# Building the band of a grouped 1-D convolution by shifted copies instead of selection matmuls, with x loaded phase by phase

## The chip, the cores and the metric

The kernel runs on all 8 cores of one Trainium2 chip, each core with 8 of the 64 batch entries and nothing exchanged between cores. The metric is the device time of the slowest core in microseconds. Before the change it is 135.36 us, the median of three runs (135.11 to 135.78).

## The reference, cut to what matters

Two layers, each `x = x + ffn(cond(x))`, on x of 64 x 64 x 1024 float32:

```python
# layer 0, cond: grouped convolution, 9 taps, 4 groups of 16 channels, plus context and bias
out = conv_general_dilated(x, weight, padding=[(4, 4)], feature_group_count=4)
out = out + einsum('nd,od->no', c, c_weight)[:, :, None] + bias[None, :, None]
# layer 0, ffn: base product, and top-2 of 8 experts with rank-16 factors
base = x @ W_base.T + b_base                    # 1024 x 1024
w = top-2 softmax weights of x @ W_router.T
lora_out = einsum('ter,eor,te->to', einsum('td,erd->ter', x, lora_A), lora_B, w) * 2
# layer 1, cond: a small MLP of the conditioning gives attention over 8 kernels of 64 x 64,
# mixed per batch entry; layer 1, ffn: as layer 0 with a threshold gate in place of top-2
```

The change touches the convolution of layer 0 and what stands around it at the start of the program.

## The kernel before, in words

**Precision.** Each float32 operand is split into a high and a low float16 part, and each product is three matmuls: high x high, high x low, low x high (`SPLITS`).

**Tiles.** A core's 8 x 64 rows are four tiles (t = 0 to 3) of 128 rows: 2 batch entries of 64 channels. There are eight steps n: n = 0 to 3 are the tiles in layer 0, n = 4 to 7 those in layer 1. A step fills `mix` (the convolution, or the mixing of channels in layer 1), DVE's `lift` adds the context (L601), ACT's `high` (L439) and DVE's `input_low` (L616) split it, and TensorE multiplies it with the weights, in eight chunks k of 128 rows, into `acc` (1024 columns, two matmuls of 512) and `gat` (136 columns: gate and low-rank factors). `turn` and `experts` add the experts' part.

**The convolution.** x_conv holds x padded, with the position split into a block and a phase of 8. Partition 8c + q of `xc` holds channel c of a group and phase q, for 8 pairs of batch entry and group, 129 blocks each. `split_x` gives `xp`, the high part by ACT (L431), the low part by DVE (L583) or, for tile 1, POOL (L324). A matmul takes 128 positions of `xp` for all 16 channels and 8 phases, and the `band`: 128 rows by 16 x 64 columns, in which row (c, q) holds the taps of channel c shifted by q. Two windows of 8 columns are added up. conv(n) is 48 matmuls of 128 columns (L957), half of them per batch entry e.

**The band before.** `pair` gets the taps by two DMAs (channels once with 6 zeros ahead, once with 7), DVE splits them into `pairs` (L776, and the helper `low`, L573), POOL makes a selection matrix `sel` (L329 to L335), and `spread_band` (L994) multiplies: 16 matmuls, four shifts for each of two windows and two parts, into `acc[0]` and `gat`. ACT (L509) and DVE (L784) copy the result into `band`. conv(0) follows. conv(1) writes `mix` as conv(0) does, so it waits for `lift(0)`.

**The first products.** The weights of layer 0 come in eight pieces of 580 KB and one of 512 KB, through a ring of six staging buffers; each is split by ACT (`split_high`, L424) and DVE (`split_low`, L573). SP issues the loads in order: taps, the two halves of tile 0 of x, tile 1, pieces 0 to 8, tile 2, and so on. TensorE meets the pieces with an order written by hand: `first(n, k, i)` is chunk k of tile n with product i, each with its waits (i = 1 needs the low part of the weights, the others the high part; i = 2 needs the low part of the input). Before, 33 such steps come first: all of tile 0 and three chunks of tile 1. Then follow the other chunks of tile 1, gate part first.

**POOL in the middle.** POOL's queue issues the accumulating loads of the two output biases (`bias0`, L387, `bias1`, L407) and the copies that put both batch entries' rows of x1 and of the mixed kernels side by side (`stack_x1`, L394, `stack_mixed`, L402: tables `aggh` and `aggl`). Layer 1's `fill` at n = 4 waits for them.

Of the kernel before, what the change touches and what calls it, by code (L numbers as in the profile page):

```python
# [6 lines left out]
F16 = mybir.dt.float16  # L7
# [58 lines left out]
def adaln_ffn(nc, x, x_conv, cond_t, conv_w, w_l0, lora_b0, b_l0, mlp_w, mlp_b2, kern, bias_k,  # L66
# [5 lines left out]
    with ExitStack() as ctx:  # L72
# [12 lines left out]
        pairs = sb("pairs", [P, 2, SPAN, CH], F16)  # L85
        sel = sb("sel", [P, P + PH - 2], F16)
# [96 lines left out]
        s_sel0 = sem("s_sel0")  # L183
        s_sel = sem("s_sel")
        s_pad = [sem(f"s_pad{i}") for i in range(2)]
        s_pair_h = sem("s_pair_h")
        s_pair_l = sem("s_pair_l")
        s_band_mm = sem("s_band_mm")
# [16 lines left out]

        s_band_h = sem("s_band_h")
# [113 lines left out]
        def _(pool):  # L320
            def split_x(t, e):
# [7 lines left out]
            nc.gpsimd.memset(sel[:, :], 0.0).then_inc(s_sel0, 1)  # L329
            pool.wait_ge(s_sel0, 1)  # L330
            nc.gpsimd.affine_select(out=sel[0:2 * CG, :], in_=sel[0:2 * CG, :], compare_op=ALU.not_equal, fill=1.0,
                                    base=PH - 2, pattern=[[-1, P + PH - 2]], channel_multiplier=PH)\
                .then_inc(s_sel0, 1)
            pool.wait_ge(s_sel0, 2)
            nc.gpsimd.affine_select(out=sel[0:2 * CG, :], in_=sel[0:2 * CG, :], compare_op=ALU.not_equal, fill=1.0,  # L335
                                    base=PH - 1 - PH * CG, pattern=[[-1, P + PH - 2]], channel_multiplier=PH)\
                .then_inc(s_sel, 1)
            nc.gpsimd.memset(pairs[2 * CG:4 * CG, :, :, :], 0.0).then_inc(s_pad[0], 1)
            pool.wait_ge(s_pad[0], 1)
# [65 lines left out]
            def bias1(t):  # L405
                stack_x1(t)
                pool.dma_start(res[:, t, :], b_l1.partition_broadcast(P), accum_op=ALU.add).then_inc(s_x1b[t], 16)  # L407
# [3 lines left out]

            for t in range(2, TILES):
                bias1(t - 2)
                if t == 2:
                    stack_mixed()
                bias0(t)
            for t in range(2, TILES):
                bias1(t)

        @block.scalar  # L420
        def _(act):
# [85 lines left out]
            def band_high(b):  # L507
                act.wait_ge(s_band_mm, b + 1)
                nc.scalar.activation(band[:, 0, PH * b:PH * (b + 1), :],  # L509
                                     acc[0][:, b * HALF:(b + 1) * HALF].rearrange("p (q o) -> p q o", q=PH), ACT.Copy)\  # L510
                    .then_inc(s_band_h, 1)
# [27 lines left out]
            high(2)  # L539
            expert_high(1)  # L540
            split_high(shared_extra[0])
# [28 lines left out]
        def _(dve):  # L570
# [16 lines left out]
            def lift(n, halves=(0, 1)):  # L587
# [9 lines left out]
                for h in halves:  # L597
                    dve.wait_ge(s_fill, 2 * n + h + 1)
                    part = mix[:, h * HALF:(h + 1) * HALF]
# [173 lines left out]
            def pair_high():  # L773
                for i in range(2):
                    dve.wait_ge(s_pair[i], 16)
                nc.vector.tensor_scalar(pairs[0:2 * CG, 0, :, :], pair[:, :, :], S_CONV, None, ALU.mult).then_inc(s_pair_h, 1)  # L776

            def pair_low():
                dve.wait_ge(s_pair_h, 1)
                low(pairs[0:2 * CG, 1, :, :], pair[:, :, :], pairs[0:2 * CG, 0, :, :], S_CONV, s_pair_l)  # L780

            def band_low(b):
                dve.wait_ge(s_band_mm, 2 + b + 1)
                nc.vector.tensor_copy(band[:, 1, PH * b:PH * (b + 1), :],  # L784
                                      gat[b][:, :].rearrange("p (q o) -> p q o", q=PH)).then_inc(s_band_l, 1)

            def side_bias():

                dve.wait_ge(s_cond, 16)
                nc.vector.tensor_scalar(fsc[:, :], fside, S_CONV, None, ALU.mult).then_inc(s_fsc, 1)  # L790

            def context():

                dve.wait_ge(s_ctx_mm, 1)
                dve.wait_ge(s_fsc, 1)
                nc.vector.scalar_tensor_tensor(  # L796
                    out=ctxb[:, :, :], in0=acc[1][:, 0:NB * CH].rearrange("p (b o) -> p b o", b=NB), scalar=S_CONV,
                    in1=fsc[:, :].unsqueeze(1).broadcast_to([P, NB, CH]), op0=ALU.mult, op1=ALU.add)\
# [26 lines left out]
            split_x(2, 0)  # L825
            split_x(2, 1)
            attention_logits()
            expert_low(0)
# [3 lines left out]
            lift(2)  # L832
            input_low(2)
            expert_low(1)
# [46 lines left out]
        def _(pe):  # L881
# [55 lines left out]
            def conv(n, halves=(0, 1)):  # L937

                for e in halves:
                    if n:  # L940
                        pe.wait_ge(s_lift, 2 * (n - 1) + e + 1)
                    for i, (a, b) in enumerate(SPLITS):
# [6 lines left out]
                        if n == 3 and i == 0 and e == 0:  # L949
                            pe.wait_ge(s_mlp_act, 5)  # L950
                        for win in range(2):
                            if n == 0:
                                pe.wait_ge((s_band_h, s_band_l)[b], win + 1)
                            for g in range(e * GROUPS, (e + 1) * GROUPS):

                                c0 = (g % GROUPS) * CG
                                m = nc.tensor.matmul(mix[:, g * P:(g + 1) * P], xp[:, n % 2, g, a, win:win + P],  # L957
# [25 lines left out]
            def spread_band(part):  # L983

                pe.wait_ge(s_sel, 1)
                pe.wait_ge(s_pad[0], 1)
                pe.wait_ge(s_pad[1], 1)
                pe.wait_ge((s_pair_h, s_pair_l)[part], 1)
                for b in range(2):
                    dst = gat[b][:, :] if part else acc[0][:, b * HALF:(b + 1) * HALF]  # L990
                    for i, r in enumerate((3, 2, 1, 0) if b == 0 else (0, 1, 2, 3)):
                        j0 = PH - 2 - 2 * r
                        first_j, last_j = max(j0, PH * b), min(j0 + SPAN, PH * (b + 1))
                        m = nc.tensor.matmul(dst[:, (first_j - PH * b) * CH:(last_j - PH * b) * CH], sel[:, j0:j0 + P],  # L994
                                             pairs[:, part, first_j - j0:last_j - j0, :].rearrange("p j o -> p (j o)"),
                                             start=(i == 0), stop=(i == 3))
                    m.then_inc(s_band_mm, 1)

            def context():

                pe.wait_ge(s_ones, 1)
                for i, (part, there) in enumerate(((cprodh, s_cprodh), (cprodl, s_cprodl))):
                    pe.wait_ge(there, 1)
                    m = nc.tensor.matmul(acc[1][:, 0:NB * CH], onesh[:, :], part[:, :, :].rearrange("p b o -> p (b o)"),
# [49 lines left out]
            warm_up(5)  # L1054
            spread_band(0)
            spread_band(1)
# [5 lines left out]
            for n, k, i in ((0, 0, 0), (0, 0, 2), (0, 1, 0), (0, 0, 1), (0, 1, 2)):  # L1062
                first(n, k, i)
            pe.wait_ge(s_ctx, 1)
            for n, k, i in ((1, 0, 0), (1, 0, 1), (0, 1, 1), (0, 2, 0), (1, 1, 0), (0, 2, 2), (1, 1, 1), (0, 2, 1),
                            (0, 3, 0), (1, 2, 0), (0, 3, 2), (0, 3, 1), (0, 4, 0)):
                first(n, k, i)
            hidden_mm0()
            for n, k, i in ((0, 4, 2), (1, 0, 2), (0, 4, 1), (0, 5, 0), (0, 5, 2), (0, 5, 1), (0, 6, 0), (0, 6, 2)):
                first(n, k, i)  # L1070
            hidden_mm1()
            for n, k, i in ((1, 1, 2), (0, 6, 1), (0, 7, 0), (1, 2, 1), (0, 7, 1), (0, 7, 2), (1, 2, 2)):
                first(n, k, i)
            late = range(3, KT)
# [3 lines left out]
            chunk(1, 3, gate=False)  # L1078
            turn(0)
            chunk(1, 4, gate=False)  # L1080
            experts(0)
            conv(2)
            chunk(1, 5, gate=False)
# [102 lines left out]
```

## Time and profile before

| | us |
|---|---|
| median of 3 runs | 135.36 |
| the profiled execution | 135.68 |
| its span, slowest core | 133.9 |
| spans of all cores | 132.4 to 133.9 |
| busy: PE | 129.0 |
| busy: DVE | 91.2 |
| busy: ACT | 50.6 |
| busy: POOL | 36.5 |

The span goes from the first to the last instruction of a core; the time of the execution has some 1.8 us around it. PE is TensorE's matmuls, PEld its weight loads, which run beside them. L numbers are lines of the kernel. A share of busy time is an average over stages; what limits a stage is read from the waits in it. A DMA wait in the brackets of a timeline row gives how long the engine stood idle before the row, and for what.

### The profile page before, as it was taken

What the parts mean: (1) busy time and instruction counts of PE and PEld (TensorE: products, weight loads), DVE (VectorE), ACT (ScalarE), POOL (GpSimd) and SP (SyncE); (2) the same over time, 40 slices, a digit from 0 to 9 for tenths busy, and PEclk for the clock granted to TensorE, in tenths of its full rate; (3) what the DMA queues carried; (4) which work ended last, traced back from release to release, by engine and by line L of the source; (5) the groups of instructions that cost most, each with busy time, mean ns of one, the idle gap of its engine ahead of it and who ended that gap; (6) DMA issues with size and microseconds to landing.
All of it is one profiled execution on the core that took longest, in us unless ns stands there. A gap on an engine that the chain in (4) does not pass through costs nothing.

```text
span 133.9 us, 2571 instructions; the slowest of 8 cores (132.4 to 133.9 us)
## 1 busy us (share of the span) xinstructions
PE 129.0 (96%) x1013; PEld 74.2 (55%) x1013; DVE 91.2 (68%) x183; ACT 50.6 (38%) x85; POOL 36.5 (27%) x61
## 2 busy tenths in 40 slices
PE   6989999999999999999999999999999999999993
PEld 1458645556484647646445457456554646464562
DVE  3288999775897989998997598656580647045031
ACT  3447786994218625031943911304040104000000
POOL 6337988600020023005755054100620000000000
PEclk9999999999999999999999999999999999999999
DMA  3999999999999999813798868644374400022022
GB/s 61 192 293 305 295 325 321 316 336 315 330 320 300 277 328 268 212 43 70 209 202 217 155 127 196 119 88 157 86 130 98 154 10 0 0 85 77 0 78 78
DMA packets 7740, 24.01 MB, mean 179 GB/s; under 512 B 1200, under 2 KB 1584, under 8 KB 7728
## 3 DMA queue, kind: packets, MB, share of 16 engines
q1 hardware_dynamic: 5360, 17.17, 40.4%
q0 software_dynamic: 2192, 6.56, 24.0%
q8 instruction: 8, 0.13, 0.4%
q10 hardware_dynamic: 176, 0.11, 0.3%
q14 instruction: 4, 0.03, 0.1%
HBM read 19.51 MB, written 2.10 MB: 161 GB/s over the span
## 4 chain that ended last, share of the span: by engine, by line
PE 85%; DVE 6%; DMA 3%; issue 2%; ACT 1%; POOL 0%
PE acc L901 55%; PE gat L895 8%; PE acc L925 8%; PE mix L957 4%; DMA aggl<-aggl 3%; PE mix L976 3%; PE mix L1052 2%; PE acc L994 2%; DVE act L601 1%; PE gat L994 1%; DVE al L616 1%; ACT ah L439 1%; DVE xp L583 1%; PE gat L935 1%; DVE ctxb L796 1%
## 5 line engine op out<-in xcount | busy, mean ns | idle before, releaser
L901 PE MATMUL acc<-w,ah 128*128 128x512 f16 (+2 forms) x272 | 68.2, 367 | 0.0
L901 PE MATMUL acc<-w,al 128*128 128x512 f16 (+2 forms) x136 | 40.1, 366 | 0.0
L901 PEld LDWEIGHTS acc<-w,ah 128*128 128x128 f16 x272 | 24.7, 98 | 22.1
L573 DVE SCALAR_TENSOR_TENSOR w<-stage,w 128x1160 f16<-128x1160 f32 (+1 forms) x16 | 21.6, 1373 | 1.5 <-ACT w L424 1.5
L901 PEld LDWEIGHTS acc<-w,al 128*128 128x128 f16 x136 | 12.7, 98 | 12.7
L424 ACT ACTIVATE w<-stage 128x1160 f16<-128x1160 f32 (+1 forms) x16 | 18.1, 1161 | 1.9 <-DMA stage<-w_l_dram 1.8
L895 PE MATMUL gat<-w,ah 128*128 128x136 f16 (+1 forms) x128 | 16.2, 223 | 0.2 <-ACT ah L439 0.2
L439 ACT ACTIVATE ah<-act 128x512 f16<-128x512 f32 x16 | 9.5, 628 | 16.7 <-DVE act L607 9.3
L709 DVE SCALAR_TENSOR_TENSOR res<-acc,res 128x512 f32<-128x512 f32 (+2 forms) x9 | 5.4, 629 | 14.5 <-PE acc L925 14.5
L895 PEld LDWEIGHTS gat<-w,ah 128*128 128x128 f16 x128 | 10.8, 98 | 5.6 <-issue 0.7
L957 PE MATMUL mix<-band,xp 128*128 128x128 f16 x192 | 11.9, 219 | 0.8 <-DVE xp L583 0.5
L895 PE MATMUL gat<-w,al 128*128 128x136 f16 (+1 forms) x64 | 12.4, 223 | 0.0
L957 PEld LDWEIGHTS mix<-band,xp 128*128 128x128 f16 x192 | 11.0, 98 | 2.0 <-DVE xp L583 0.7
L616 DVE TENSOR_TENSOR al<-act,ah 128x512 f16<-128x512 f32 x16 | 10.9, 719 | 0.5 <-ACT ah L439 0.3
L387 POOL DMA_DIRECT2D res<-b_l_dram x4 | 3.7, 920 | 26.9 <-DVE res L693 26.9
L458 ACT ACTIVATE hwh<-gat 128x128 f16<-128x128 f32 x8 | 2.2, 275 | 21.0 <-PE gat L935 20.9
L607 DVE SCALAR_TENSOR_TENSOR act<-mix,aggb 128x512 f32<-128x512 f32 x8 | 5.2, 685 | 5.4 <-PE mix L976 5.4
L925 PE MATMUL acc<-lora,hwh 128*128 128x512 f16 (+2 forms) x34 | 8.5, 366 | 0.0
L394 POOL DMA_DIRECT2D x1s<-x1h x8 | 4.7, 632 | 12.8 <-ACT x1h L465 12.8
L447 ACT ACTIVATE ex<-lg,nmax 128x8 f32<-128x8 f32 x4 | 1.2, 297 | 17.9 <-DVE nmax L663 17.9
L394 POOL DMA_DIRECT2D x1s<-x1l x8 | 4.1, 521 | 12.2 <-DVE x1l L700 12.2
L895 PEld LDWEIGHTS gat<-w,al 128*128 128x128 f16 x64 | 6.4, 100 | 1.5
(130 smaller groups left out, 143.1 us busy)
## 6 DMA issues: line engine op xcount, KB each, us to landing
stage<-w_l_dram SPq DMA_DIRECT2D x8, 580.5 KB, 11.8
stage<-w_l_dram SPq DMA_DIRECT2D x8, 580.0 KB, 11.3
res<-b_l_dram POOLq DMA_DIRECT2D x8, 512.0 KB, 7.0
res<-x_dram SPq DMA_DIRECT2D x4, 512.0 KB, 15.8
out_dram<-res SPq DMA_DIRECT2D x7, 256.0 KB, 2.1
xc<-x_conv_dram SPq DMA_DIRECT2D x3, 516.0 KB, 8.2
stage<-lora_b_dram SPq DMA_DIRECT2D x2, 512.0 KB, 6.6
x1s<-x1h POOLq DMA_DIRECT2D x8, 128.0 KB, 4.9
```

Of the source, the lines that this page charges most:

```text
L394: pool.dma_start(x1s[batch_rows((e + part) % 2), t, e, :], (x1h, x1l)[part][batch_rows(e), :])\
L424: nc.scalar.activation(pieces[p][1], staged(p), ACT.Copy, scale=S_W).then_inc(s_split_h, 1)
L439: nc.scalar.activation(half_of(ah[:, n % 2], n, h), half_of(act32[:, n % 2], n, h), ACT.Copy)\
L573: return nc.vector.scalar_tensor_tensor(out=dst, in0=full, scalar=scale, in1=high, op0=ALU.mult, op1=ALU.subtract).then_inc(done, 1)
L607: nc.vector.scalar_tensor_tensor(out=half_of(act32[:, n % 2], n, h), in0=part.rearrange("p (j n) -> p j n", n=P), scalar=1.0 / S_AGG, in1= ...
L616: nc.vector.tensor_tensor(half_of(al[:, n % 2], n, h), half_of(act32[:, n % 2], n, h), half_of(ah[:, n % 2], n, h), ALU.subtract).then_inc ...
L709: nc.vector.scalar_tensor_tensor(out=res[:, t, cols], in0=sums(n, c0, c1), scalar=PSUM1, in1=res[:, t, cols], op0=ALU.mult, op1=ALU.add).t ...
L895: m = nc.tensor.matmul(gat[n % 2][:, 0:width], operand(n, a, k), w[:, k, b, L:L + width], start=(k == 0 and i == 0), stop=(k == KT - 1 and ...
L901: nc.tensor.matmul(sums(n, c0, c1), operand(n, a, k), w[:, k, b, c0:c1], start=(k == 0 and i == 0), stop=False)
L925: m = nc.tensor.matmul(sums(n, c0, c1), (hwh, hwl)[a][:, n % 2, :], lora[layer(n)][:, b, c0:c1], start=False, stop=(i == 2))
L957: m = nc.tensor.matmul(mix[:, g * P:(g + 1) * P], xp[:, n % 2, g, a, win:win + P], band[:, b, PH * win:PH * (win + 1), c0:c0 + CG], start= ...
L976: m = nc.tensor.matmul(mix[:, c0:c0 + CH], x1s[:, t, e, j * P:(j + 1) * P], part[:, e, t, :], start=(i == 0), stop=(i == 1))
```

## The change

The taps are no longer spread by matmuls. The order of rows is changed to partition 16q + c, so that two phases (32 rows) hold the same taps as the next two, shifted by two columns. DVE writes the split taps straight into rows 0 to 31 of the zeroed `band` (`tap_rows(part, 0)`), and six copies put them, shifted, into the other three blocks of 32 rows: ACT two of the high part, DVE one of the high part and three of the low part. The host's x_conv keeps its rows 8c + q; the loads read them through `by_phase`, as 8 x 16 rows. `sel`, `pairs` and their semaphores are gone. conv(1) now fills `acc[1]`, which is free, and does not wait for `lift(0)`; the context product goes to `gat[0]`, and `side_bias` to ACT. TensorE's warm-up is 12 matmuls instead of 5. The first list has 36 steps (four chunks of tile 1), with the first step that needs low weights fifth. The order of some ACT and DVE operations in the head and around tile 2 follows. POOL issues `stack_x1(0)` and `stack_mixed` ahead of `bias0(2)` and `bias1(0)`.

```diff
+        def filled(n):
+            return acc[1] if n == 1 else mix
+        def by_phase(rows):
+            return rows.rearrange("(c q) g b -> q c g b", q=PH)
+        def tap_rows(part, r):
+            return band[2 * CG * r:2 * CG * (r + 1), part, PH - 2 - 2 * r:PH - 2 - 2 * r + SPAN, :]
...
-                sp.dma_start(xc[:, t % 2, :, :], x_conv[t, :, :, :]).then_inc(s_xc[t], 16)
+                sp.dma_start(xc[:, t % 2, :, :], by_phase(x_conv[t, :, :, :])).then_inc(s_xc[t], 16)
...
-                sp.dma_start(xc[:, 0, g0:g0 + GROUPS, :], x_conv[0, :, g0:g0 + GROUPS, :]).then_inc(s_xc0[e], 16)
+                sp.dma_start(xc[:, 0, g0:g0 + GROUPS, :], by_phase(x_conv[0, :, g0:g0 + GROUPS, :])).then_inc(s_xc0[e], 16)
...
-            nc.gpsimd.memset(sel[:, :], 0.0).then_inc(s_sel0, 1)
...
+            nc.gpsimd.memset(band[:, 1, :, :], 0.0).then_inc(s_band0[1], 1)
...
             bias0(0)
             bias0(1)
+            stack_x1(0)
+            stack_mixed()
+            bias0(2)
+            bias1(0)
+            stack_x1(1)
+            bias0(3)
+            bias1(1)
             for t in range(2, TILES):
-                bias1(t - 2)
-                if t == 2:
-                    stack_mixed()
-                bias0(t)
-            for t in range(2, TILES):
+                stack_x1(t)
                 bias1(t)
...
+            def band_copy(part, r):
+                act.wait_ge((s_band_h, s_band_l)[part], 1)
+                nc.scalar.activation(tap_rows(part, r), tap_rows(part, 0), ACT.Copy)\
+                    .then_inc((s_band_h, s_band_l)[part], 1)
...
-            band_high(0)
-            band_high(1)
+            band_copy(0, 1)
+            band_copy(0, 2)
             split_x(0, 0)
             context_high()
+            side_bias()
             split_x(0, 1)
...
-            split_high(2)
-            for p in range(3, 7):
+            for p in range(2, 6):
                 split_high(p)
             hidden0()
+            split_high(6)
...
-            nc.vector.memset(pairs[4 * CG:P, :, :, :], 0.0).then_inc(s_pad[1], 1)
-            pair_high()
-            pair_low()
-            band_low(0)
-            band_low(1)
+            nc.vector.memset(band[:, 0, :, :], 0.0).then_inc(s_band0[0], 1)
+            taps_high()
+            taps_low()
+            band_copy(0, 3)
+            for r in range(1, 4):
+                band_copy(1, r)
             split_x(0, 0)
-            side_bias()
             split_x(0, 1)
             context()
             lift(0)
             input_low(0)
-            lift(1, (0,))
+            lift(1)
             split_low(0)
-            lift(1, (1,))
             split_low(1)
+            split_low(2)
             input_low(1, (0,))
-            split_low(2)
+            split_low(3)
             input_low(1, (1,))
-            split_low(3)
...
-                    if n:
+                    if n >= 2:
                         pe.wait_ge(s_lift, 2 * (n - 1) + e + 1)
...
+                        if n == 0:
+                            pe.wait_ge((s_band_h, s_band_l)[b], 4)
...
-            warm_up(5)
-            spread_band(0)
-            spread_band(1)
+            warm_up(12)
             conv(0, (0,))
             context()
             conv(0, (1,))
             conv(1)
...
             pe.wait_ge(s_ctx, 1)
+            for n, k, i in ((0, 0, 0), (0, 0, 2), (0, 1, 0), (0, 1, 2), (0, 0, 1), (1, 0, 0), (1, 1, 0), (1, 0, 1),
+                            (0, 1, 1), (0, 2, 0), (1, 2, 0), (1, 1, 1), (0, 2, 2), (0, 2, 1), (0, 3, 0), (1, 3, 0),
+                            (0, 3, 2)):
                 first(n, k, i)
```

## Rows read from the trace of the kernel before

**Rows 1.** The spans and clocks: core, span, mean granted TensorE clock.

```profile
core 7: 133.9 us, clock 0.999
```

**Rows 2.** Windows: us, PE PEld DVE ACT POOL busy (x), PEclk, DMA share, GB/s.

```profile
17.55:62.50 44.95, 44.95 (x353) 26.74 (x354) 39.49 (x71) 22.35 (x34) 12.29 (x19) 1.00 0.90 274
62.50:131.60 69.10, 68.80 (x530) 38.04 (x527) 39.32 (x95) 18.36 (x37) 13.18 (x21) 1.00 0.45 107
```

**Rows 3.** Chain of waits, head: start us, us, what.

```profile
1.20 2.31 PE mix L1052 x5
...
3.62 2.29 PE acc L994 x8
5.91 1.85 PE gat L994 x8
...
17.55 0.22 PE gat L895
...
18.20 0.06 PE gat L895
...
18.69 0.06 PE gat L895
```

**Rows 4.** Timeline of DVE, ACT, POOL: start us, us, instruction, [idle before it <-releaser].

```profile
2.91 0.56 DVE L776 TENSOR_SCALAR pairs<-pair 32x640 f16<-32x640 f32 x1 [0.98 <-DMA pair<-conv_w_dram]
3.50 0.81 DVE L573 SCALAR_TENSOR_TENSOR pairs<-pair,pairs 32x640 f16<-32x640 f32 x1
6.44 0.63 ACT L431 ACTIVATE xp<-xc 128x516 f16<-128x516 f32 x1
9.29 0.18 DVE L790 TENSOR_SCALAR fsc<-cond 128x64 f32<-128x64 f32 x1
10.17 1.16 ACT L431 ACTIVATE xp<-xc 128x516 f16<-128x516 f32 x2 [2.06 <-DMA xc<-x_conv_dram]
10.88 2.23 POOL L324 TENSOR_TENSOR xp<-xc,xp 128x516 f16<-128x516 f32 x2 [2.07 <-ACT xp L431]
11.97 1.25 ACT L439 ACTIVATE ah<-act 128x512 f16<-128x512 f32 x2 [0.64 <-DVE act L601]
13.12 2.21 ACT L424 ACTIVATE w<-stage 128x1160 f16<-128x1160 f32 x2
14.18 0.68 DVE L601 TENSOR_TENSOR act<-mix,ctxb 128x512 f32<-128x512 f32 x1
14.79 1.35 DVE L573 SCALAR_TENSOR_TENSOR w<-stage,w 128x1160 f16<-128x1160 f32 x1
...
19.92 1.17 ACT L424 ACTIVATE w<-stage 128x1160 f16<-128x1160 f32 x1 [0.40 <-DMA stage<-w_l_dram]
...
23.70 1.17 ACT L424 ACTIVATE w<-stage 128x1160 f16<-128x1160 f32 x1 [0.64 <-DMA stage<-w_l_dram]
```

**Rows 5.** Windows of the head, and the DMA issue row of x: KB each, us.

```profile
2.00:6.00 4.00, 3.90 (x13) 1.56 (x12) 1.37 (x2) 1.61 (x3) 2.07 (x3) 1.00 0.92 170
10.00:20.00 10.00, 9.63 (x105) 6.51 (x103) 9.45 (x13) 7.88 (x11) 8.39 (x13) 1.00 0.97 309
...
xc<-x_conv_dram SPq DMA_DIRECT2D x3, 516.0 KB, 8.2
```

**Rows 6.** Timeline and chain around the copy of aggl and layer 1's first fill.

```profile
61.41 0.98 POOL L407 DMA_DIRECT2D res<-b_l_dram  x1
...
66.11 4.49 DMA aggl<-aggl
...
70.84 0.19 PE L976 MATMUL mix<-aggh,x1s 128*128 128x64 f16 x1 [0.28 <-DMA aggl<-aggl]
```

**Rows 7.** The kernel tensor: issue, landing, first use by DVE.

```profile
29.36 0.73 SPq L308 DMA_DIRECT2D kern_t<-kern_dram  x1
kern_t<-kern_dram SPq DMA_DIRECT2D x1, 256.0 KB, 17.6
...
51.39 2.29 DVE L761 TENSOR_TENSOR xc<-kern_t,attb 128x2048 f32<-128x2048 f32 x1
```

More of the change, by code:

```diff
@@ L204, in adaln_ffn @@
         s_aggl = sem("s_aggl")
+        s_band0 = [sem(f"s_band0_{i}") for i in range(2)]
         s_band_h = sem("s_band_h")
@@ L326, in split_x @@
                     .then_inc(s_xl[t][e], 1)
-            nc.gpsimd.memset(sel[:, :], 0.0).then_inc(s_sel0, 1)
[L330 to L339, printed above, removed]
+            nc.gpsimd.memset(band[:, 1, :, :], 0.0).then_inc(s_band0[1], 1)
+            pool.wait_ge(s_band0[1], 1)
             nc.gpsimd.memset(onesh[:, :], 1.0).then_inc(s_ones, 1)
@@ L405, in bias1 @@
             def bias1(t):
-                stack_x1(t)
+                pool.wait_ge(s_x1h, t + 1)
+                pool.wait_ge(s_x1l, t + 1)
                 pool.dma_start(res[:, t, :], b_l1.partition_broadcast(P), accum_op=ALU.add).then_inc(s_x1b[t], 16)
@@ L505, in context_high, with side_bias @@
                 nc.scalar.activation(cprodh[:, :, :], cprod[:, :, :], ACT.Copy).then_inc(s_cprodh, 1)
[L507 to L511, printed above, removed]
+            def side_bias():
+                act.wait_ge(s_cond, 16)
+                nc.scalar.activation(fsc[:, :], fside, ACT.Copy, scale=S_CONV).then_inc(s_fsc, 1)
+            def band_copy(part, r):
+                act.wait_ge((s_band_h, s_band_l)[part], 1)
+                nc.scalar.activation(tap_rows(part, r), tap_rows(part, 0), ACT.Copy)\
+                    .then_inc((s_band_h, s_band_l)[part], 1)
             act.dma_start(pair[CG:2 * CG, :, :], conv_w[:, PH - 1:PH - 1 + SPAN, :]).then_inc(s_pair[1], 16)
             act.dma_start(cond[:, :], cond_t).then_inc(s_cond, 16)
-            band_high(0)
-            band_high(1)
+            band_copy(0, 1)
+            band_copy(0, 2)
             split_x(0, 0)
             context_high()
+            side_bias()
             split_x(0, 1)
@@ L538, in _ @@
             attention_exp()
-            high(2)
+            high(2, (0,))
             expert_high(1)
+            high(2, (1,))
             split_high(shared_extra[0])
@@ L598, in lift @@
                     dve.wait_ge(s_fill, 2 * n + h + 1)
-                    part = mix[:, h * HALF:(h + 1) * HALF]
+                    part = filled(n)[:, h * HALF:(h + 1) * HALF]
                     if layer(n) == 0:
@@ L771, in mixed_low, with taps_high, taps_low, band_copy @@
                         S_AGG, s_aggl)
-            def pair_high():
+            def taps_high():
                 for i in range(2):
                     dve.wait_ge(s_pair[i], 16)
[L776 to L790, printed above, removed]
+                dve.wait_ge(s_band0[0], 1)
+                nc.vector.tensor_scalar(tap_rows(0, 0), pair[:, :, :], S_CONV, None, ALU.mult).then_inc(s_band_h, 1)
+            def taps_low():
+                dve.wait_ge(s_band_h, 1)
+                dve.wait_ge(s_band0[1], 1)
+                low(tap_rows(1, 0), pair[:, :, :], tap_rows(0, 0), S_CONV, s_band_l)
+            def band_copy(part, r):
+                dve.wait_ge((s_band_h, s_band_l)[part], 1)
+                nc.vector.tensor_copy(tap_rows(part, r), tap_rows(part, 0)).then_inc((s_band_h, s_band_l)[part], 1)
             def context():
@@ L796, in context @@
                 nc.vector.scalar_tensor_tensor(
-                    out=ctxb[:, :, :], in0=acc[1][:, 0:NB * CH].rearrange("p (b o) -> p b o", b=NB), scalar=S_CONV,
+                    out=ctxb[:, :, :], in0=gat[0][:, 0:NB * CH].rearrange("p (b o) -> p b o", b=NB), scalar=S_CONV,
                     in1=fsc[:, :].unsqueeze(1).broadcast_to([P, NB, CH]), op0=ALU.mult, op1=ALU.add)\
@@ L981, in fill @@
                 (conv, mix_channels)[layer(n)](n)
[L983 to L997, printed above, removed]
             def context():
@@ L1003, in context @@
                     pe.wait_ge(there, 1)
-                    m = nc.tensor.matmul(acc[1][:, 0:NB * CH], onesh[:, :], part[:, :, :].rearrange("p b o -> p (b o)"),
+                    m = nc.tensor.matmul(gat[0][:, 0:NB * CH], onesh[:, :], part[:, :, :].rearrange("p b o -> p (b o)"),
                                          start=(i == 0), stop=(i == 1))
@@ L1060, in _ @@
             conv(1)
[L1062 to L1063 removed]
             pe.wait_ge(s_ctx, 1)
[L1065 to L1066 removed]
+            for n, k, i in ((0, 0, 0), (0, 0, 2), (0, 1, 0), (0, 1, 2), (0, 0, 1), (1, 0, 0), (1, 1, 0), (1, 0, 1),
+                            (0, 1, 1), (0, 2, 0), (1, 2, 0), (1, 1, 1), (0, 2, 2), (0, 2, 1), (0, 3, 0), (1, 3, 0),
+                            (0, 3, 2)):
                 first(n, k, i)
             hidden_mm0()
[L1069 removed]
+            for n, k, i in ((1, 0, 2), (0, 3, 1), (0, 4, 0), (1, 1, 2), (0, 4, 2), (0, 4, 1), (1, 2, 1), (0, 5, 0),
+                            (0, 5, 2)):
                 first(n, k, i)
             hidden_mm1()
[L1072 removed]
+            for n, k, i in ((1, 3, 1), (0, 5, 1), (0, 6, 0), (0, 6, 2), (1, 2, 2), (0, 6, 1), (0, 7, 0), (0, 7, 1),
+                            (0, 7, 2), (1, 3, 2)):
                 first(n, k, i)
[L1074 removed]
+            late = range(4, KT)
             for k in late:
@@ L1077, in _ @@
             logits()
-            chunk(1, 3, gate=False)
+            chunk(1, 4, gate=False)
             turn(0)
-            chunk(1, 4, gate=False)
+            chunk(1, 5, gate=False)
             experts(0)
             conv(2)
-            chunk(1, 5, gate=False)
             turn(1)
```

16 lines of the change are left out of this document (3 added, 13 removed).

## The prediction

> **What bounds the kernel now.** I first read the span and clock of the cores, then the windows, then the chain of waits, and last the timeline of the head. The slowest core has a granted clock of 0.999 [rows 1], so no throttling enters. The windows [rows 2] say that TensorE is busy for all 44.95 us from 17.55 to 62.50, and for 68.80 of the 69.10 us from there to 131.60. The missing 0.3 us is one wait of 0.28, for the copy of aggl [rows 6]. The multiplications are the same before and after, so from 17.55 on at most 0.28 us can be won. What can change is when this dense stretch starts and how much of the product work is done by then. The chain of waits through the head [rows 3] reads: warm-up, band built by selection matmuls (3.62 to 7.76), then DVE's copy of it, conv of tiles 0 and 1, and the first products. It becomes dense at 17.55, with five of the `first` steps done (the fifth is (0,1,2), the last ahead of the first wait for `high(1)`). From there one step (a matmul of 136 columns and two of 512) recurs every 0.49 us (18.20, 18.69) [rows 3].
>
> The waits of the head show a second limit close behind the first. ACT waits 2.06 us for tile 1 of x until 10.17, and for weight pieces 4, 5 and 6 the first until 19.92, the last until 23.70 [rows 4]. The DMA engines are 0.97 busy from 10 to 20 us at 309 GB/s [rows 5], and on average 0.90 over the whole first dense stretch [rows 2]. So the head has little time to give back on TensorE unless x and weights are there.
>
> **What the edits remove and add on the engines.** Removed from the path: the 16 selection matmuls, 3.62 to 7.76, some 4.1 us, with ACT's and DVE's copies of the band out of PSUM behind them [rows 3]. The DMA of the taps and the 0.56 and 0.81 us of DVE that split them (2.91 to 4.31 [rows 4]) stay. The memset ahead of them is of 1024 f16 values per partition where it had 1280, and is over before the taps land, as now. Added: six copies of 32x640 values. ACT has two of the high part. The nearest row is its 0.63 us for 128x516 [rows 4], so 0.6 to 0.8 each: from 3.5 to 5.0. DVE has one of the high part, then three of the low part. No row has such a copy (f16 to f16); the bounds are 0.18 us (fsc, 64 elements) and 0.81 (the low taps, 640 elements of two operands) [rows 4]; I take 0.56, the high taps, 640 elements of one. High band ready at 5.0, low band at 4.31 + 4 x 0.56 = 6.6 (5.0 to 7.6). The twelve warm-up matmuls take 12 x 0.46 (2.31 us for five [rows 3]) and end at 6.7, or sooner if the faster pace sets in. The split of x tile 0 follows on ACT, at 6.44 + 0.63 before [rows 4], so conv(0) would begin at about 7, and not behind the last selection matmul at 7.76: some 0.8 us sooner. side_bias moves from DVE to ACT, 0.18 us, inside ACT's 2.06 us wait for tile 1; worth nothing. If that cover went, it would cost 0.2.
>
> **What is late next: tile 1.** conv(1) now fills acc[1] and no longer waits for lift(0), so it depends on x tile 1 and its splits alone. Let x tile 1 land at 10.17 + d, and the weights d later than now. ACT's two splits take 1.16, its two `high(0)` 1.25 [rows 4]: 12.58 + d. Pieces arrive (23.70 - 19.92)/2 = 1.89 us apart, so counted back from 19.92 pieces 0 and 1 land at 12.36 + d and 14.25 + d. Each takes ACT 1.1 to 1.17 (2.21 for two [rows 4]): high part of piece 0 at 13.7 + d, of piece 1 at 15.4 + d, `high(1)` at 16.65 + d. POOL ends its two subtractions at 13.11 + d, conv(1) 8 matmuls later at 13.6 + d, DVE lifts half 1 by 14.2 + d (0.68) and has the low part of piece 0 by 15.6 + d (1.35) [rows 4]. TensorE: steps (0,0,0), (0,0,2) from 13.7 + d; (0,1,0), (0,1,2) from 15.4 + d to 16.4 + d; (0,0,1) to 16.87 + d; then (1,0,0) has its operand and the stretch is dense. Five steps are done at 16.87 + d, where before they were done at 17.55. The change of the start is d - 0.68.
>
> The list then takes 36 steps before the gate-only part, where it had 33, so it asks for each weight piece later; step (0,7,0) is the 33rd, 14 us after the dense start, and piece 7 is late only by some us. I take no stall there. `gate0(0)` on DVE then starts three steps later, beside the shift, and DVE is busy for 39.49 of the 44.95 us of that stretch [rows 2], so no gain is counted there.
>
> **What is d?** The diff also changes how x is read. The source of every x load was 128 rows one after the other; now it is 8 blocks (the phase) of 16 rows (the channel), while the tile still has 128 rows. Bytes and row length are the same. If the work is handed to the 16 DMA engines along the first dimension, only 8 can share one load. Each of these gets 2 x 64.5 KB of the 1032 KB of tiles 0 and 1 (516 KB each [rows 5]) ahead of the weights, where it had 64.5 KB. A weight piece still needs all its engines, so it comes when the loaded ones are through. The bounds: d = 0 if the split still goes by 16; 64.5 KB more at the rate per engine of 10 to 20 us (309/16 = 19.3 GB/s) is 3.3 us; at that of the head, 2 to 6 us (170/16 = 10.6 GB/s), 6.1 us. While the other eight engines wait at the ring of six staged pieces, the loaded ones may run faster than 19.3, and then d is under 3.3. I take 2.8. No trace row shows a load of this queue with a first dimension of eight, so this is the open point of the whole sum. I hold eight likelier, because the first dimension is the only thing about the load that the edit touches, and because tile and source, with 128 and 8, have eight as their largest common cut; what speaks against it is that bytes, row length and tile are as before, and that the profile tells nothing of how a load is cut.
>
> The Trainium skill ("DMA: Bandwidth & Descriptors", section "Rules for kernel authors") says that the engine count is set by the slowest dimension that is not 1, so an outermost dimension below 16 confines the DMA to that many engines; by that rule the eight-engine case is what happens here, and d is above zero. If the rule did not hold, the sum would be the first rival's. No run here has shown it so far.
>
> **What the POOL order brings.** `stack_mixed` is now ahead of the accumulating load of the layer-1 bias (512 KB, issued at 61.41, in flight beside the copies), and the copy of aggl takes 4.49 us from issue to landing [rows 6]. With less beside it the 0.28 us of TensorE wait goes. In exchange `stack_x1(1)` stands behind two bias loads of 1 us each; it waits for DVE's x1l anyway. Bounds: -0.28, and +1 if the chain of DVE work that ends in aggl starts later than TensorE is shifted. I take -0.28.
>
> **Sum.** d - 0.68 - 0.28 with d = 2.8 is +1.84 us. The profiled execution is 135.68 us with a span of 133.9; it becomes 137.5. It stood 0.32 above the median of 135.36, so the forecast is 137.2.
>
> **Rivals.** (A) The x loads still spread over all 16 engines: d = 0, and the time is 135.36 - 0.68 - 0.28 = 134.4, faster. For it: nothing in the bytes or rows changes. Against it: the count of blocks. The tap copies and tile 0 could be a us slower without a change of this sum, since tile 1 ends last. (B) Eight engines, but most of d is hidden: the loaded engines catch up at the pace they have when the other eight are idle, and stalls of the first microseconds (170 GB/s at a share of 0.92 busy [rows 5]) are set by time and not by bytes. It decides below d = 1.5: -0.5 to +0.5, about 135.4. (C) Eight engines, and the delay also lands later. Tiles 2 and 3 of x add 2 x 32 KB per loaded engine, another 3.3 us by the same rate, in the stretch where the engines are 0.90 busy [rows 2]. The kernel tensor took 17.6 us from its issue at 29.36, so it landed at 47.0, and DVE uses it at 51.39 [rows 7]: a slack of 4.4 us against 6 us of lateness. DVE has little idle time there [rows 2], and its chain ends in the aggl copy. This adds 1 to 2 us: 138.7. The same price comes from TensorE standing idle before conv(1), if it then falls back to the pace of the warm-up (0.46 us for each 512 columns, where a step of 1160 columns now takes 0.49 [rows 3]). That gap would be some 3 us, from conv(0) at 10 to tile 1 at 13.
>
> **How the numbers follow.** Forecast (eight engines, d of 2 to 3.5) 0.45, A 0.22, B 0.13, C 0.20. Half a per cent, 0.68 us, is about what a measurement here can tell from no change. Faster by more: A, and the edge of B: 0.24. Within: B and the low edge of the forecast: 0.14. Slower: 0.62. The range reaches from the lower side of A (133.9, if aggl and the earlier conv(0) give 0.5 more) to the upper part of C, 139.0; the forecast's own range is 136.2 to 138.2.
>
> **What would show it.** In the timeline of after: the conv on TensorE starts at 6.5 to 7 (the band was the limit; right) or not; ACT's wait for tile 1 of x ends at 12 to 14 (eight engines) or near 10.2 (sixteen, forecast wrong); pieces 4 to 6 land 1 to 3 us later than 19.92 to 23.70; the dense stretch starts near 19.7 with five steps done; the wait for aggl is gone. If the mean DMA share of 2 to 10 us stays high with the same GB/s and tile 1 lands near 10, step "d" has failed.

## The result, and the profile after

The changed kernel takes 142.24 us (median of five runs, 142.16 to 142.44). The ratio to the kernel before is 1.050, with a 95% interval of 1.047 to 1.053. It is 6.9 us slower, and I had forecast 1.8 us. In some executions of a program on all eight cores, some cores take longer, at a lower granted clock than in the others; such executions are left out of the times below.

First the windows of the kernel after (us, busy of PE, PEld, DVE, ACT, POOL, granted clock of TensorE as a share of full, DMA share, GB/s):

```profile
2.00:6.00 4.00, 3.30 (x11) 1.15 (x9) 3.03 (x5) 2.42 (x3) 1.04 (x1) 1.00 0.51 124
6.00:12.00 6.00, 4.55 (x48) 4.03 (x49) 2.64 (x6) 1.94 (x4) 1.15 (x1) 0.72 1.03 189
10.00:20.00 10.00, 5.58 (x65) 4.72 (x64) 5.03 (x7) 4.46 (x7) 3.40 (x4) 0.84 0.99 286
```

From 2 to 6 us, when the loads of x are most of what is in flight, the DMA engines are 0.51 busy where they were 0.92 [rows 5]: half of the sixteen. From 6 to 12 all are busy, but move only 189 GB/s. TensorE's granted clock, 0.999 on average before [rows 1], is 0.72 and 0.84 in the last two stretches: TensorE was at the lower of its two levels, 1.2 of 2.4 GHz, for a part of both.

The packet count of the queue that carries x and the weights says the same as the busy share (packets, MB, share of the time of 16 engines), first before, then after:

```profile
q1 hardware_dynamic: 5360, 17.17, 40.4%
```

```profile
q1 hardware_dynamic: 5320, 17.17, 41.4%
```

The megabytes are the same, and 40 packets are gone, all of them under 512 bytes (1200 such packets before, 1160 after). There are five loads of x, so each has eight small packets less, as if each engine that takes part in a load added one. Every run below fits: 5360 where the x loads have a first dimension of 128 or 16, 5320 where all five have 8, and 5344 where two of them have 8.

The chain of waits through the head of the kernel after (start us, us, what) answers to [rows 3]:

```profile
1.97 0.60 SPq L287
...
2.62 13.25 DMA xc<-x_conv_dram
...
15.89 0.65 ACT xp L430
...
16.60 1.15 POOL xp L328
...
17.80 3.48 PE acc L956 x32
...
21.30 0.69 DVE act L605
22.00 1.36 DVE w L577
...
23.40 0.23 PE gat L894
```

One load of x holds the whole chain for 13 us. Nothing of the band or its copies is on it, and of the weights only DVE's split of piece 0, behind `lift(1)`. The timeline says the same of ACT, POOL and TensorE, against [rows 4]:

```profile
6.76 0.64 ACT L430 ACTIVATE xp<-xc 128x516 f16<-128x516 f32 x1 [1.90 <-DMA xc<-x_conv_dram]
7.45 2.74 PE L956 MATMUL mix<-band,xp 128*128 128x128 f16 x24 [2.15 <-ACT xp L430]
9.71 0.64 ACT L430 ACTIVATE xp<-xc 128x516 f16<-128x516 f32 x1 [1.66 <-DMA xc<-x_conv_dram]
15.89 1.16 ACT L430 ACTIVATE xp<-xc 128x516 f16<-128x516 f32 x2 [5.54 <-DMA xc<-x_conv_dram]
16.58 4.68 PE L956 MATMUL acc<-band,xp 128*128 128x128 f16 x48 [4.27 <-ACT xp L430]
16.60 2.68 POOL L328 TENSOR_TENSOR xp<-xc,xp 128x516 f16<-128x516 f32 x2 [7.46 <-ACT xp L430]
17.99 2.21 ACT L423 ACTIVATE w<-stage 128x1160 f16<-128x1160 f32 x2
```

Tile 1 of x lands at 15.89 us, 5.7 later than before. Over all eight cores it lands at 13.8 to 15.9, where it landed at 8.5 to 10.2; the medians, 14.5 and 9.2, are 5.3 apart. In both kernels the slowest core is the one where it lands last. ACT does not wait for a weight piece now: the pieces are there before it gets to them. Steps (0,0,0) to (0,1,2) are done at 23.07; the fifth, (0,0,1), starts at 23.40 and ends 0.49 later, at 23.9. Before, five were done at 17.55. That is 6.35 us; the rest of the span, 140.4 - 23.9 = 116.5, is what it was (133.9 - 17.55 = 116.35). So the head holds all but some 0.15 us of the loss. Behind it two waits changed places. These are TensorE's waits in the kernel after (us in total, times, longest):

```profile
PE acc L956 <- ACT xp L430: 4.3, 1, 4.3
PE mix L956 <- ACT xp L430: 2.2, 1, 2.2
...
PE mix L1024 <- issue: 0.4, 1, 0.4
PE gat L894 <- DVE w L577: 0.2, 1, 0.2
```

The wait for aggl [rows 6] is gone; one of 0.36 us at the mixed bias (L1024) is new.

### The profile page after: what moved, and what is told of

Its sections match the earlier page's. It is cut to its first block, busy times and chain, and to the rows that moved or that the text cites. A ratio compares the mean times of both kernels' runs of the same rounds, so it can differ in the third digit from the quotient of the medians.

```text
span 140.4 us, 2549 instructions; the slowest of 8 cores (138.2 to 140.4 us)
## 1 busy us (share of the span) xinstructions
PE 129.7 (92%) x1004; PEld 75.7 (54%) x1004; DVE 91.9 (65%) x184; ACT 50.6 (36%) x86; POOL 34.7 (25%) x58
## 2 busy tenths in 40 slices
DMA packets 7700, 24.01 MB, mean 171 GB/s; under 512 B 1160, under 2 KB 1544, under 8 KB 7688
## 3 DMA queue, kind: packets, MB, share of 16 engines
q1 hardware_dynamic: 5320, 17.17, 41.4%
## 4 chain that ended last, share of the span: by engine, by line
PE 84%; DMA 9%; DVE 2%; SPq 1%; POOL 1%; issue 1%; ACT 0%
PE acc L900 58%; DMA xc<-x_conv_dram 9%; PE gat L894 8%; PE acc L924 7%; PE mix L956 4%; PE mix L975 3%; PE acc L956 2%; DVE w L577 1%; SPq L287 1%; POOL xp L328 1%; PE gat L934 1%; DVE act L605 0%; ACT xp L430 0%; PE mix L1024 0%; SPq L298 0%
## 5 line engine op out<-in xcount | busy, mean ns | idle before, releaser
L713 DVE SCALAR_TENSOR_TENSOR res<-acc,res 128x512 f32<-128x512 f32 (+2 forms) x9 | 5.4, 628 | 14.5 <-PE acc L924 14.5
L620 DVE TENSOR_TENSOR al<-act,ah 128x512 f16<-128x512 f32 x16 | 11.4, 750 | 4.6 <-ACT ah L438 4.6
L956 PE MATMUL mix<-band,xp 128*128 128x128 f16 x144 | 9.9, 235 | 2.2 <-ACT xp L430 2.2
L956 PEld LDWEIGHTS mix<-band,xp 128*128 128x128 f16 x144 | 9.5, 107 | 3.6 <-ACT xp L430 2.9
L956 PE MATMUL acc<-band,xp 128*128 128x128 f16 x48 | 4.5, 278 | 4.4 <-ACT xp L430 4.3
L430 ACT ACTIVATE xp<-xc 128x516 f16<-128x516 f32 x8 | 4.7, 628 | 9.1 <-DMA xc<-x_conv_dram 9.1
```

What stands on the lines that cost most here:

```text
L430: nc.scalar.activation(xp[:, t % 2, g0:g0 + GROUPS, 0, 0:BLK], xc[:, t % 2, g0:g0 + GROUPS, :], ACT.Copy).then_inc(s_xh[t][e], 1)
L620: nc.vector.tensor_tensor(half_of(al[:, n % 2], n, h), half_of(act32[:, n % 2], n, h), half_of(ah[:, n % 2], n, h), ALU.subtract).then_inc ...
L713: nc.vector.scalar_tensor_tensor(out=res[:, t, cols], in0=sums(n, c0, c1), scalar=PSUM1, in1=res[:, t, cols], op0=ALU.mult, op1=ALU.add).t ...
L956: m = nc.tensor.matmul(filled(n)[:, g * P:(g + 1) * P], xp[:, n % 2, g, a, win:win + P], band[:, b, PH * win:PH * (win + 1), c0:c0 + CG], ...
```

## The experiments

**The rows laid out before the launch.** My theory was that the view by phase costs everything, as it gives each load a first dimension of 8.

```diff
-            return rows.rearrange("(c q) g b -> q c g b", q=PH)
+            return rows
...
-        .reshape(BATCH // 2, 2, GROUPS, CG, BLK, PH).transpose(0, 3, 5, 1, 2, 4)\
+        .reshape(BATCH // 2, 2, GROUPS, CG, BLK, PH).transpose(0, 5, 3, 1, 2, 4)\
```

> The changed kernel, but the rows of x_conv are laid out as phase, channel before the launch, so that every x load reads 128 rows one after the other. Theory 1 (the first dimension of 8 confines a load to 8 of the 16 DMA engines, and all the loss comes from there): tile 1 lands near 10.2 us as in the kernel before, and the time is 134.4, 1 us below before. Theory 2 (what costs is that neighbouring rows of a load lie 33 KB apart in memory): the same 134.4, as this undoes both. Theory 3 (the new head itself, its copies, order or warm-up, costs most of the 6.9 us): above 138, with tile 1 at 10.2.

Measured: 135.15 us, ratio 0.997 (0.9935 to 0.9999). Tile 1 landed at 8.96. The new head is sound; the way x was read made the loss. The landing on the eight cores, 8.6 to 9.7 us, is that of the kernel before. But only 0.3% is won, not 0.7%.

**A first dimension of 16, rows as scattered.**

```diff
-            return rows.rearrange("(c q) g b -> q c g b", q=PH)
+            return rows.rearrange("(a c) g b -> c a g b", c=16)
```

> The changed kernel with the rows of every x load permuted another way: 16 blocks of 8 rows in the source, the rows of a block 16 rows apart; the data land in the wrong partitions, so the convolution's values are not the reference's. Addresses are about as scattered as in the changed kernel, but the first dimension is 16. Theory 1: tile 1 lands near 10.2 and the time equals that of the run with the rows laid out before the launch, 134.4. Theory 2: tile 1 lands near 15.9 and the time is near 142.

Measured: 136.62 us, ratio 1.007 (1.003 to 1.011). Tile 1 landed at 11.41 on the slowest core (9.8 to 11.4 on the eight), and the clock of 10 to 20 us was 0.83 there. The result lies between the two theories, and near the first: 5.6 of the 7.1 us between the changed kernel and the one with laid-out rows go with the count, and 1.5 remain with scattered rows. A part of the 1.5 is the clock: the slowest core is the only one of the eight whose clock fell.

**The kernel before with nothing but the new loads** (the two halves of tile 0 are changed the same way):

```diff
-                sp.dma_start(xc[:, t % 2, :, :], x_conv[t, :, :, :]).then_inc(s_xc[t], 16)
+                sp.dma_start(xc[:, t % 2, :, :], x_conv[t, :, :, :].rearrange("(c q) g b -> q c g b", q=PH)).then_inc(s_xc[t], 16)
...
```

> The kernel before with nothing changed but the x loads, which read through the view by phase; the rows land in another order than the band expects, so the convolution's values are not the reference's. Theories 1 and 2: tile 1 lands 5.7 us later, at 15.9, and the dense stretch starts 5.5 to 7 us later: 141 to 142.5. Theory 3: less than 1 us over before, 135.4 to 136.4.

Measured: 141.6 us, ratio 1.046 (1.038 to 1.054). Tile 1 landed at 14.3 to 15.4 us on the seven cores of its trace whose spans, 137.6 to 139.8, are like the changed kernel's. The loads alone make nearly all of the loss.

**Matmuls in the gap ahead of conv(1).**

```diff
             conv(0, (1,))
+            for _ in range(18):
+                nc.tensor.matmul(gat[1][:, :], warm[:, 0:P], warm, start=True, stop=True)
             conv(1)
```

> The changed kernel with 18 matmuls of 512 columns of zeros into a free PSUM buffer ahead of conv(1), to keep TensorE busy while it waits for tile 1. Theory: part of the loss (the dense stretch starts at 23.9 where the landing alone gives 22.6) is that the conv after the idle gap runs at the lower clock; then the granted clock of 10 to 20 us rises from 0.84, conv(1) ends at 19.8 and not 21.3, and the time is 1.2 us below the changed kernel's, 141.0. Rival: the split on POOL and the operand splits end last anyway, and the time stays within 0.3 of 142.2.

Measured: ratio 1.039 (1.031 to 1.048), against 1.050 (1.047 to 1.053). The intervals touch, and only two executions count, of 140.72 and 141.09 us; what the gap costs is therefore read from the trace. The window from 10 to 20 us of this kernel:

```profile
10.00:20.00 10.00, 9.22 (x96) 6.16 (x97) 5.58 (x8) 4.43 (x7) 3.98 (x5) 1.00 0.95 293
```

and its timeline:

```profile
15.30 1.16 ACT L430 ACTIVATE xp<-xc 128x516 f16<-128x516 f32 x2 [5.32 <-DMA xc<-x_conv_dram]
...
16.00 3.38 PE L956 MATMUL acc<-band,xp 128*128 128x128 f16 x48 [0.56 <-ACT xp L430]
19.22 0.22 PE L894 MATMUL gat<-w,ah 128*128 128x136 f16 x1
```

With TensorE kept busy the clock is whole, and from the landing of tile 1 to the first product it takes 3.9 us, not 5.2 (15.89 to 21.11). In the changed kernel TensorE stood idle for 4.27 us, and then 32 matmuls of conv(1) took 3.48 us, 0.109 each, where 0.056 is the pace before (2.68 us for 48): that is 1.2 GHz for 2.4. By the end of the fifth step 1.0 of the 1.3 us is left (7.0 us from the landing, not 8.0), as TensorE waits 0.43 us for the low part of piece 0 where it waited 0.17. The other half us between the spans of the two traces (138.9 and 140.4) is the landing, which came 0.6 us earlier here by chance. So the idle gap costs 1.0 us, a little under the 1.2 that I expected.

**POOL's old order**, on the version with laid-out rows:

```diff
-            stack_x1(0)
-            stack_mixed()
-            bias0(2)
-            bias1(0)
...
+                bias1(t - 2)
+                if t == 2:
+                    stack_mixed()
+                bias0(t)
```

> The version with the rows of x laid out before the launch, with POOL's order of bias loads and stacking copies put back to that of the kernel before. Theory: the new order is what took the 0.28 us of TensorE's wait for aggl away, so the wait is back (0.2 to 0.6 us, since TensorE now comes earlier) and the time is 0.2 to 0.6 above 135.15. Rival: the copies land in time either way; no wait, same time.

Measured: 136.22, ratio 1.005 (1.002 to 1.008): 1.07 us above the version with the new order. TensorE's wait is back, and larger than the 0.2 to 0.6 us expected. First the timeline of POOL and TensorE with the old order:

```profile
61.94 0.98 POOL L402 DMA_DIRECT2D res<-b_l_dram  x1
...
65.84 1.03 POOL L397 DMA_DIRECT2D aggl<-aggl  x2 [0.51 <-DVE aggl L573]
...
71.36 0.19 PE L971 MATMUL mix<-aggh,x1s 128*128 128x64 f16 x1 [1.09 <-DMA aggl<-aggl]
```

then the copies into aggl, by their tile, in the same kernel

```profile
DMA to landing us min/median/max: 4.8/4.8/4.8
```

and with the new order:

```profile
DMA to landing us min/median/max: 1.7/1.7/1.8
```

The copies were issued at the same time in both (65.84 and 65.82). Ahead of them, or not, lies the accumulating load of 512 KB issued at 61.94: 3 us of landing. Five of the eight cores wait for the copy, by 0.5 to 1.1 us.

**bias_low early**, on the version with laid-out rows; the same swap for ACT's bias_high:

```diff
             split_x(3, 0)
-            split_x(3, 1)
             bias_low()
+            split_x(3, 1)
```

> The version with the rows of x laid out before the launch, with bias_high and bias_low between the two halves of the split of tile 3, not behind both. Theory (the head's gain of 0.84 us is partly given back where TensorE waits 0.36 us for the low part of the mixed bias, because DVE's chain from gate0(0) starts later): that wait goes and the time falls by 0.3 to 0.4, to 134.8. Rival: the next wait of the same DVE chain, at layer 1's first fill, takes it over: 135.1.

Measured: 134.74, ratio 0.995 (0.992 to 0.997). The wait at L1024 is gone, and no other stands in its place; the medians are 0.4 us apart, as the theory has it, though the intervals of the two versions overlap. This is the fastest version, 0.6 us below the kernel before and 7.5 below the changed one.

**Late tiles by 8**: tiles 2 and 3 with a first dimension of 8, tiles 0 and 1 as the rows were laid out:

```diff
-                sp.dma_start(xc[:, t % 2, :, :], by_phase(x_conv[t, :, :, :])).then_inc(s_xc[t], 16)
+                rows = by_phase(x_conv[t, :, :, :])
+                if t >= 2:
+                    rows = rows.rearrange("(c q) g b -> q c g b", q=PH)
+                sp.dma_start(xc[:, t % 2, :, :], rows).then_inc(s_xc[t], 16)
```

> The version with the rows of x laid out before the launch, but tiles 2 and 3 of x are loaded with a first dimension of 8 (rows land in the wrong partitions, so their convolution's values are not the reference's). Theory: their lateness is covered, the whole loss comes from tile 1 in the head; within 0.4 of 135.15. Rival (C of the prediction: the late tiles hold up DVE's chain): 1 to 2 us more, 136.2 to 137.2.

Measured: 138.36, ratio 1.023 (1.016 to 1.029). The theory that they are covered fell, and the rival was too small: 3.2 us. The timeline of this kernel:

```profile
34.56 1.17 ACT L433 ACTIVATE xp<-xc 128x516 f16<-128x516 f32 x2 [1.90 <-DMA xc<-x_conv_dram]
49.34 1.16 ACT L433 ACTIVATE xp<-xc 128x516 f16<-128x516 f32 x2 [3.75 <-DMA xc<-x_conv_dram]
...
52.13 0.38 PE L1027 MATMUL mix<-wbs,onesh 128*128 128x512 f16 x1 [3.08 <-issue]
```

Tile 3 lands at 49.34. ACT's split of it stands ahead of `bias_high` in ACT's queue, and TensorE waits 3.08 us for the mixed bias. In the changed kernel ACT waits for neither tile 2 nor tile 3 (it takes up tile 3 at 51.82, 7 us later than with the rows laid out), and the 0.36 us at the mixed bias stand in the version with laid-out rows too. So the late tiles cost nothing that shows there: the head's delay covers theirs, and a repair of the head alone would have brought it out.

**Eight blocks of near rows**, by one unused row behind each 16:

```diff
-            return rows
+            return rows.rearrange("(q c) g b -> q c g b", q=PH)[:, 0:CG, :, :]
...
+    x_conv = _np.pad(x_conv, ((0, 0), (0, 0), (0, 1), (0, 0), (0, 0)))\
```

> The version with the rows of x laid out by phase before the launch, but with one unused row behind each 16, so that every x load has a first dimension of 8 while its rows lie next to each other. Theory 1 (the count of 8 alone makes the loss): tile 1 lands at 15 to 16 us, and the time is 141 to 142.5. Theory 2 (the scattered rows carry part of it, as the load with 16 scattered blocks landed 1.2 us later than before, at 11.4): tile 1 lands at 13 to 14.5 and the time is 139 to 140.5.

Measured: 141.24, ratio 1.043 (1.039 to 1.048). Tile 1 landed at 14.21 on the slowest core (13.1 to 15.0 on the eight). A window, and a line of ACT's timeline, of this kernel:

```profile
6.00:12.00 6.00, 3.99 (x52) 2.96 (x50) 3.60 (x6) 1.47 (x4) 1.31 (x1) 1.00 1.04 204
```

```profile
14.21 1.16 ACT L430 ACTIVATE xp<-xc 128x516 f16<-128x516 f32 x2 [5.48 <-DMA xc<-x_conv_dram]
```

The count of 8 with near rows makes 6.1 of the 7.1 us over 135.15; scattered rows add 1.0 here and 1.5 with sixteen engines. The landing is that of theory 2, the time that of theory 1: both have a share. Landing and time do not go in step here, as the clock of 10 to 20 us was 0.66, lower than the changed kernel's 0.84.

**Weights held back until x is there**, on the changed kernel:

```diff
             load_conv(1)
+            sp.wait_ge(s_xc[1], 16)
             for p in range(LAYER_PIECES):
```

> The changed kernel, but SP waits for tile 1 of x before it issues the first weight piece, so that the other eight DMA engines stand idle while x is loaded. My sum took tile 1 as 2.8 us late (it was 5.7). Theory P (the eight loaded engines lose speed because the other eight already move weights: 189 GB/s over all sixteen from 6 to 12 us): tile 1 lands at 9 to 11.5, the pieces follow 1.9 us apart, and the time is 137 to 139. Theory Q (a load on eight engines is as slow by itself): tile 1 lands at 14 to 16, all weights come after it, and the time is 143 or more.

Measured: 143.58, ratio 1.053 (1.046 to 1.059). A window, and ACT's timeline, of this kernel:

```profile
6.00:12.00 6.00, 3.96 (x52) 2.89 (x50) 3.66 (x6) 1.96 (x5) 1.16 (x1) 1.00 0.41 115
```

```profile
11.98 1.16 ACT L431 ACTIVATE xp<-xc 128x516 f16<-128x516 f32 x2 [3.38 <-DMA xc<-x_conv_dram]
17.07 1.17 ACT L424 ACTIVATE w<-stage 128x1160 f16<-128x1160 f32 x1 [2.89 <-DMA stage<-w_l_dram]
```

With x alone, the engines are 0.41 busy, under one half. Tile 1 lands at 11.98, 1.8 us late and not 5.7; over the eight cores it lands at 11.2 to 12.2, at the median 2.6 late and not 5.3. That is half a us outside of P's range and 2 us short of Q's. So half of the delay or more (2.7 us by the medians, 3.9 by the slowest cores) comes from the weights on the other engines.

The packets show it too, since those of x have 4128 bytes (2064 in the halves of tile 0) and those of the weights 4640 or more. Of the 189 GB/s that the changed kernel moved from 6 to 12 us, 96 were x and 94 weights, by the sizes of the packets that started then. With the weights held back all of the 115 were x, although the last packet of tile 1 was through at 11.3. What the two halves get in each other's way over is open. It is not the total rate alone, as 189 GB/s is well below the 282 of the same stretch with the rows laid out.

By time, P's forecast failed. The pieces now come too late (the first at 17.07), TensorE waits for them and its clock falls to 0.66 from 20 to 30 us.

**conv(1) back in mix**, on the fastest version:

```diff
-            return acc[1] if n == 1 else mix
+            return mix
...
-                    if n >= 2:
+                    if n:
```

> The fastest version so far (rows laid out before the launch, bias_low early), with conv(1) put back into mix, waiting for lift(0). Theory (tile 1 and piece 1 of the weights end last in the head, so the spare PSUM buffer is worth little): the operands of tile 1 come at most 1 us later and 0.3 to 0.8 us of the gain goes: 135.0 to 135.5. Rival: the landing of piece 1 hides it all, 134.7.

Measured: 134.75, ratio 0.989 (0.984 to 0.993); the kernel before, run beside it, took 136.31 and not 135.46 as beside the fastest version, so I compare the times. My theory fell, the rival holds: the spare buffer is worth nothing that shows in them. On seven of the eight cores TensorE still waits for the split weights behind conv(1), 0.2 to 0.5 us.

**POOL's new order alone**, on the kernel before; the diff is that of the change.

> The kernel before with POOL's new order of bias loads and stacking copies and nothing else. Theory (the new order takes away just the 0.28 us that TensorE waited for aggl): the wait goes and the time falls by 0.2 to 0.3, to 135.1 to 135.2, so the head with rows laid out before the launch is worth another 0.3 to 0.4 us (134.74 with bias_low early). Rival: the new order alone gives all of the 0.6 us and the new head none: 134.7.

Measured: 135.18, ratio 0.999 (0.997 to 1.001). The wait for aggl is gone from its trace, but the gain, if it is one, is inside the noise, so the rival's 134.7 is out. In the trace of the kernel before this wait stands on the slowest core alone, which is why so little is won by its loss. The rest of the way to 134.74, some 0.4 us, is by this difference the new head's.

## Why the prediction failed, step by step

- *What bounds the head.* Right: tile 1 of x and not the band ends last. The six copies (the four of DVE took 1.37 us in all, 0.34 each, below my 0.56) and the band were ready before tile 0. The step "conv(0) starts at about 7" came out at 7.45, but by luck. I had the warm-up end at 6.7; it ended at 5.3, and TensorE then waited 2.15 us for tile 0 of x, which the new loads had made late as well. It landed at 6.76, and with the rows laid out at 5.11, where conv(0) starts at 6.30.
- *The question of d.* The call that eight engines carry each load was right. The run with held-back weights shows it in one number, a DMA share of 0.41, the changed kernel with 0.51 from 2 to 6 us, and both in the 40 packets less. The Trainium skill ("DMA: Bandwidth & Descriptors", section "Rules for kernel authors") has it that the slowest dimension sets the count of engines; the traces agree, with these two shares.
- *The size of d* is the step that failed: 2.8 taken, 5.7 measured (13.8 to 15.9 on the eight cores against 8.5 to 10.2). I priced the extra 64.5 KB at 19.3 GB/s per engine, the pace of sixteen engines that share one stream. I let the loaded eight run faster while the others idle. They did the opposite: the unloaded eight were not idle but ahead, moving weights that nobody could use yet, and the load that everyone waited for went slower beside them. Per engine it was 189/16 = 11.8 GB/s from 6 to 12 us. With the weights held back, 115 GB/s over 0.41 x 16 = 6.6 busy engines is 17.5, and the delay was 1.8 to 2.6 us, at or under my 2.8. My upper bound had about the right pace, 10.6 GB/s and 6.1 us, but I had taken it for a matter of the first microseconds. The scattered rows, which I had given no price, are in the 5.7 too: near rows landed 1.7 us earlier on the slowest core, 0.9 at the median.
- *Weights d later than before.* Wrong: they were early, at the cost of x. ACT had no wait for them.
- *The formula for the start, d - 0.68.* With d = 5.7 it gives 22.6; measured 23.9. Of the 1.3 us, 1.0 is the lower clock after the idle gap of 4.3 us, which I had put into rival C and left out of the sum. The rest is TensorE's pause before the fifth step (23.07 to 23.40), for the low part of piece 0, which DVE makes behind `lift(1)` (21.30). With d = -1.2 (laid-out rows, the slowest core of each trace; the medians of the eight cores differ by 0.15 only) it gives 15.7; measured 16.7 (15.23 for the third step and three steps of 0.49), because piece 1 of the weights, at 14.0, then ends last, as it does not come earlier with x.
- *POOL's order, -0.28.* The wait went, as said. Without the new order it is 1.09 us on the laid-out version: TensorE is ready 0.3 us earlier there, and the copy landed 0.5 later than before.
- *`gate0(0)` starts three steps later, no price.* It is not free, if it is what delays the mixed bias by 0.36 us. An earlier place for the bias took that wait away; that `gate0(0)` is its origin was not tested.
- *Rival A (sixteen engines), 134.4.* The run with laid-out rows is that case: 135.15, and 134.74 once the new wait is taken away. Its price was 0.3 too good even then.
- *Rival C.* Its late tiles are true as a mechanism, 3.2 us by themselves, but hidden in the changed kernel behind the head's delay. Its other half, the slow pace after TensorE's idle gap, did happen: I had the gap at some 3 us and the price at 1 to 2, and it was 4.3 and 1.0.

Of the 6.9 us, then: 5.7 is tile 1's landing, 1.0 the clock, 0.3 the pause before the fifth step, 0.36 the mixed bias, less 0.28 for aggl. With the 0.68 that my sum gives the new head, and that no run shows by itself, this closes to 6.4 against 6.5 in the span. The other 0.4 is the choice of execution: the profiled one of the kernel before took 0.32 us more than its median, that of the changed kernel 0.08 less.

## What to carry to other kernels

Look at the first dimension of a load's source before its bytes: a view that only reorders rows halved the DMA engines of a load here, and the profile shows it as a busy share near one half while nothing else is queued, and as fewer small packets for the same bytes. Such a load was hurt twice, as the other half of the engines ran ahead with later loads and slowed it. First dimensions of 16 and of 128 kept all the engines here; lay the rows out for that, and price an edit of the head at what lands last, not at the matmuls it removes.

## What the runs showed of the hardware that I had not expected

- Eight loaded DMA engines beside eight that load something else moved 189 GB/s in all, at a share of 1.03, where sixteen that shared each load moved 282 (the laid-out version, the same 6 to 12 us). Being busy did not mean moving at pace.
- Rows of 4 KB that lie apart were slower to read than neighbouring ones. With sixteen engines and rows 66 KB apart tile 1 landed at 11.41 against 8.96, with eight engines and rows 33 KB apart at 15.89 against 14.21; by the medians of the eight cores it is 1.1 and 0.9 us. I have no run that says why.
- An accumulating load delays what is queued behind it. 32 KB copies within the core landed 4.8 us after issue with one accumulating load of 512 KB ahead on the same queue, and 1.7 without it.
